# Statistics that read two of the image's bands from their working buffers, in three parts, and another order of the first pieces

## What was changed

The first two bands are loaded ahead of everything, and `bn_stats` reads the 12 image rows that lie in both as six groups of 512 elements from `x_band`: the 4 rows of band 0's second block row and the 8 rows of band 1. The image array on the host leaves these rows out, so 61 loads remain. The moments come in three parts (39 loads and the six band groups, 16 loads, 6 loads). GpSimd, and no longer VectorE, multiplies mean and rstd. K and Q of pieces 0 and 1 are projected, then the output bias, then V of both, then the first scores. `spread_q` goes block row by block row and waits for each row's piece by itself.

```diff
-STAT_LOADS = HEIGHT // STAT_ROWS
+BAND_ROWS = BLOCK + STRIP
+STAT_LOADS = (HEIGHT - BAND_ROWS) // STAT_ROWS
+BAND_GROUPS = BAND_ROWS * WIDTH // STAT_PIECE
-STAT_PARTS = (0, 3 * STAT_LOADS // 4, STAT_LOADS)
+STAT_PARTS = (0, STAT_LOADS - 22, STAT_LOADS - 6, STAT_LOADS)
+STAT_GROUPS = tuple(n * STAT_PIECES + (BAND_GROUPS if n else 0) for n in STAT_PARTS)
...
+            load_band(0)
+            load_band(1)
             for n in range(STAT_LOADS):
...
-            load_band(0)
-            load_band(1)
...
+            def average(part):
+                pe.wait_ge(avg_in, part + 1)
+                return nc.tensor.matmul(o_bank[:, 0:2], group_avg[:, part], moments[:, part],
+                                        start=part == 0, stop=part == PARTS_OF_STATS - 1)
+            for part in range(PARTS_OF_STATS - 1):
+                average(part)
             pe.wait_ge(stat_read, STAT_LOADS - 3)
             for m in range(WARM_UP):
                 nc.tensor.transpose(t_bank[:, 0:PARTS], ident[:], ident[:])
-            pe.wait_ge(avg_in, 2)
-            nc.tensor.matmul(o_bank[:, 0:2], group_avg[:, 1], moments[:, 1], start=False, stop=True).then_inc(avg_out, 1)
+            average(PARTS_OF_STATS - 1).then_inc(avg_out, 1)
...
                 pe.wait_ge(k_ready, at(n))
-                pe.wait_ge(q_biased, at(n))
+                if n > AHEAD:
+                    pe.wait_ge(q_biased, at(n))
...
-            for n in range(AHEAD):
-                if n == EARLY:
-                    scores(0, 0)
+            for n in range(EARLY):
                 project_k(n)
                 project_q(n)
-                if n == 0:
-                    project_bias()
+            project_bias()
+            for n in range(EARLY):
+                project_v(n)
+            scores(0, 0)
+            for n in range(EARLY, AHEAD):
+                project_k(n)
+                project_q(n)
                 project_v(n)
...
             nc.gpsimd.tensor_tensor(norm[:, 1:2], var_eps[:], minus_half[:], ALU.pow).then_inc(rstd_ready, 1)
+            pool.wait_ge(rstd_ready, 1)
+            nc.gpsimd.tensor_tensor(norm[:, 2:3], norm[:, 0:1], norm[:, 1:2], ALU.mult).then_inc(mean_ready, 1)
...
-                pool.wait_ge(q_biased, at(piece_seen(G, t * SPAN) + 1))
                 pool.wait_ge(s_made, at(2 * (J - 1)))
-                for g in range(HG):
-                    for r in range(2):
+                for r in range(2):
+                    pool.wait_ge(q_biased, at(piece_number(G + r, t * SPAN // PIECE) + 1))
+                    for g in range(HG):
...
+            band_parts = [x_band[:, 0].rearrange("p k (c b q) -> p (k c) b q", b=BAND_B, q=QB)[:, half * 32:(half + 1) * 32, 1]
+                          for half in range(2)]
+            band_parts += [x_band[:, 1].rearrange("p k n -> p (k n)")[:, k * STAT_PIECE:(k + 1) * STAT_PIECE] for k in range(4)]
+            for b in range(2):
+                dve.wait_ge(x_loaded[b], at(16))
+                for k in ((0, 1), (2, 3, 4, 5))[b]:
+                    nc.vector.bn_stats(stats[:, k, :], band_parts[k])
...
-            nc.vector.tensor_tensor(norm[:, 2:3], norm[:, 0:1], norm[:, 1:2], ALU.mult).then_inc(mean_ready, 1)
...
-            for n in range(AHEAD + 1):
+            for n in range(EARLY):
                 round_x(n)
                 split_x(n)
                 if n == 0:
                     dve.wait_ge(mean_seen, 1)
                     nc.vector.tensor_tensor(b_all[:], b_in[:], th_bank[:, 0:3 * HG], ALU.subtract).then_inc(bias_ready, 1)
-                if n == 1:
-                    ...
+            dve.wait_ge(out_bias_made, 1)
+            nc.vector.tensor_tensor(b_out[:], b_out[:], th_bank[:, 0:1], ALU.add).then_inc(out_bias_ready, 1)
+            keep_v(0)
+            round_x(2)
+            split_x(2)
+            keep_v(1)
+            add_bias(0, 0)
+            add_bias(0, 1)
+            round_x(3)
+            split_x(3)
+            keep_v(2)
```

More of the change, by code:

```diff
@@ L63 @@
 STAT_BUFS = 8
-STAT_LOADS = HEIGHT // STAT_ROWS
+BAND_ROWS = BLOCK + STRIP
+STAT_LOADS = (HEIGHT - BAND_ROWS) // STAT_ROWS
 STAT_PIECE = 512
 STAT_PIECES = STAT_ROWS * WIDTH // STAT_PIECE
-STAT_PARTS = (0, 3 * STAT_LOADS // 4, STAT_LOADS)
+BAND_GROUPS = BAND_ROWS * WIDTH // STAT_PIECE
+STAT_PARTS = (0, STAT_LOADS - 22, STAT_LOADS - 6, STAT_LOADS)
+STAT_GROUPS = tuple(n * STAT_PIECES + (BAND_GROUPS if n else 0) for n in STAT_PARTS)
+PARTS_OF_STATS = len(STAT_PARTS) - 1
 PT_OWN, PT_SHARED = 10, 6
@@ L95, in build @@
         ident = sb("ident", [PARTS, PARTS])
-        group_avg = sb("group_avg", [PARTS, 2, PARTS])
+        group_avg = sb("group_avg", [PARTS, PARTS_OF_STATS, PARTS])
         head_mask = sb("head_mask", [PARTS, 2])
         edge_block = sb("edge_block", [PARTS, 2])
-        moments = sb("moments", [PARTS, 2, 2])
+        moments = sb("moments", [PARTS, PARTS_OF_STATS, 2])
         var_eps = sb("var_eps", [PARTS, 1])
@@ L131, in build @@
         q_diag = sb("q_diag", [PARTS, 2, HG, 2, 4, 2 * QB])
-        stats = q_diag[:].rearrange("p j g r i q -> p (j g r i q)")[:, 0:STAT_LOADS * STAT_PIECES * 6].rearrange(
+        stats = q_diag[:].rearrange("p j g r i q -> p (j g r i q)")[:, 0:STAT_GROUPS[-1] * 6].rearrange(
             "p (a s) -> p a s", s=6)
@@ L324, in _ @@
             pe.wait_ge(tables_ready, 1)
-            pe.wait_ge(avg_in, 1)
-            nc.tensor.matmul(o_bank[:, 0:2], group_avg[:, 0], moments[:, 0], start=True, stop=False)
+            def average(part):
[4 more added lines that the diff above has]
+                average(part)
             pe.wait_ge(stat_read, STAT_LOADS - 3)
@@ L689, in _ @@
             nc.vector.memset(probs[:], 0.0)
-            def channel_statistics(part):
-                n0, n1 = STAT_PARTS[part:part + 2]
-                for n in range(n0, n1):
+            band_parts = [x_band[:, 0].rearrange("p k (c b q) -> p (k c) b q", b=BAND_B, q=QB)[:, half * 32:(half + 1) * 32, 1]
[5 more added lines that the diff above has]
+                    nc.vector.bn_stats(stats[:, k, :], band_parts[k])
+            for part in range(PARTS_OF_STATS):
+                for n in range(STAT_PARTS[part], STAT_PARTS[part + 1]):
                     buf_no = n % STAT_BUFS
@@ L696, in channel_statistics @@
                     for k in range(STAT_PIECES):
-                        ins = nc.vector.bn_stats(stats[:, n * STAT_PIECES + k, :],
+                        ins = nc.vector.bn_stats(stats[:, BAND_GROUPS + n * STAT_PIECES + k, :],
                                                  stat_in[:, buf_no, k * STAT_PIECE:(k + 1) * STAT_PIECE])
                     ins.then_inc(stat_read, 1)
-                dve.wait_ge(stat_read, n1)
+                dve.wait_ge(stat_read, STAT_PARTS[part + 1])
                 m = moments[:, part]
-                then(nc.vector.bn_aggr(m, stats[:, n0 * STAT_PIECES:n1 * STAT_PIECES].rearrange("p a s -> p (a s)")))
+                then(nc.vector.bn_aggr(m, stats[:, STAT_GROUPS[part]:STAT_GROUPS[part + 1]].rearrange("p a s -> p (a s)")))
                 then(nc.vector.tensor_tensor(var_eps[:], m[:, 0:1], m[:, 0:1], ALU.mult))
                 nc.vector.tensor_tensor(m[:, 1:2], m[:, 1:2], var_eps[:], ALU.add).then_inc(avg_in, 1)
-            for part in range(2):
-                channel_statistics(part)
             nc.vector.memset(k_all[:, :, 0].rearrange("p g b k -> p g (b k)"), 0.0)
@@ L850 @@
         "group_avg_d": np.ascontiguousarray(np.stack([
-            (group_of[:, None] == group_of[None, :]).astype(np.float32) * np.float32((n1 - n0) / STAT_LOADS / GROUP_CH)
-            for n0, n1 in zip(STAT_PARTS, STAT_PARTS[1:])], axis=1)),
+            (group_of[:, None] == group_of[None, :]).astype(np.float32) * np.float32((n1 - n0) / STAT_GROUPS[-1] / GROUP_CH)
+            for n0, n1 in zip(STAT_GROUPS, STAT_GROUPS[1:])], axis=1)),
         "head_mask_d": np.where(head_of[:, None] % 2 == np.arange(2)[None, :], np.float32(-SCALE), np.float32(0)),
@@ L870 @@
         b, part = divmod(core, CORES_PER_IMAGE)
+        others = np.delete(x[b], np.s_[part * OWN_ROWS:part * OWN_ROWS + BAND_ROWS], axis=1)
         edges = [BLOCKED if part == 0 else 0.0, BLOCKED if part == CORES_PER_IMAGE - 1 else 0.0]
@@ L874 @@
             "x_image_d": np.ascontiguousarray(
-                x[b].reshape(CH, STAT_LOADS, STAT_ROWS * WIDTH).transpose(1, 0, 2)),
+                others.reshape(CH, STAT_LOADS, STAT_ROWS * WIDTH).transpose(1, 0, 2)),
             "x_d": in_bands(padded[b, :, part * OWN_ROWS:(part + 1) * OWN_ROWS + 2 * BLOCK]),
```

## What the kernel has to compute

```python
def _gn(v, G=32, eps=1e-5):
    g = v.reshape(B_, G, C_ // G, H_, W_)
    m = jnp.mean(g, axis=(2, 3, 4), keepdims=True)
    s = jnp.var(g, axis=(2, 3, 4), keepdims=True)
    return ((g - m) / jnp.sqrt(s + eps)).reshape(v.shape)

proj = xt @ w_in.T + b_in                  # q, k, v of every token
...                                        # k, v: 3x3 blocks of 4x4 around each block
scores = jnp.einsum('bhvnqd,bhvnkd->bhvnqk', q, k) * scale + amask
attn = jax.nn.softmax(scores, axis=-1)
out = jnp.einsum('bhvnqk,bhvnkd->bhvnqd', attn, v)
...
out = out @ w_out.T + b_out
x = x + _L0_conv_ref(_gn(x), ...)
```

## The kernel as it stood

| | before |
|---|---|
| median of 3 runs | 855.05 us (853.53 to 856.03) |
| profiled execution, its own time | 857.73 us |
| its span, core 2 (the slowest) | 855.9 us |
| spans of the eight cores | 847.3 to 855.9 us |
| busy: PE, DVE, ACT, POOL | 727.2, 709.2, 699.7, 636.5 us |
| chain that ended last | PE 80%, issue 9%, DMA 3% |

### One profiled run, no edit

The page is one execution under the profiler, slowest core; times in us unless marked ns, Lnnn a source line. Parts: engine busy times, 40 slices in busy tenths (PEclk is TensorE's granted clock), DMA queues, the critical chain, the costliest instruction groups (busy, mean ns, idle before and its releaser), DMA issues.

```text
span 855.9 us, 43193 instructions; the slowest of 8 cores (847.3 to 855.9 us)
## 1 busy us (share of the span) xinstructions
PE 727.2 (85%) x16600; PEld 598.2 (70%) x16600; DVE 709.2 (83%) x3304; ACT 699.7 (82%) x2658; POOL 636.5 (74%) x1706
## 2 busy tenths in 40 slices
PE   0000079999999899999999999999999999999996
PEld 0000067888878788888888788788888888888875
DVE  5677968888888788888888888788888888888884
ACT  0000018899899799999999999999999999999995
POOL 6150015766778688888988888888888888888883
PEclk9999999999999999999999999999999999999999
DMA  8999955224323232333233323332333233223101
GB/s 257 321 330 333 322 155 165 57 60 116 105 51 108 86 101 56 102 101 100 56 102 103 101 57 101 92 101 52 105 102 90 65 105 102 53 53 92 30 17 51
DMA packets 44588, 97.45 MB, mean 114 GB/s; under 512 B 10208, under 2 KB 29152, under 8 KB 41312
## 3 DMA queue, kind: packets, MB, share of 16 engines
q1 hardware_dynamic: 42528, 94.54, 37.6%
q10 hardware_dynamic: 1856, 0.15, 0.2%
HBM read 52.18 MB, written 8.39 MB: 71 GB/s over the span
## 4 chain that ended last, share of the span: by engine, by line
PE 80%; issue 9%; DMA 3%; ACT 2%; ACTq 2%; POOL 2%; DVE 1%; POOLq 0%; DVEq 0%
PE s_bank L399 19%; PE t_bank L419 17%; PE o_bank L447 15%; PE kq_bank L349 12%; PE th_bank L419 6%; PE v_bank L374 6%; PE y_bank L459 5%; ACTq L501 2%; DMA bias_raw<-pce_d 2%; ACT probs L543 1%; POOL bias_all L610 1%; DMA bias_raw<-bias_raw 1%; ACT pt_sb L551 1%; DVE probs L752 0%; DVE o_parts L772 0%
## 5 line engine op out<-in xcount | busy, mean ns | idle before, releaser
L649 POOL TENSOR_SCALAR probs<-probs,inv_sum 128x144 f32<-128x144 f32 x1024 | 374.7, 385 | 95.1 <-DVE inv_sum L761 95.1
L543 ACT ACTIVATE probs<-probs,minus_max 128x144 f32<-128x144 f32 x1024 | 410.0, 408 | 0.5 <-DVE minus_max L752 0.4
L752 DVE CUSTOM_DVE_ANT_0 probs<-s_bank,bias_all 128x144 f32<-128x144 f32 x1024 | 253.2, 302 | 69.1 <-PE s_bank L399 66.5
L638 POOL TENSOR_TENSOR q_diag<-q_all,head_mask 128x128 f32<-128x128 f32 x512 | 200.8, 423 | 22.7 <-ACT q_all L532 22.7
L419 PE MATMUL t_bank<-ident,probs 128*128 128x128 f32 x1024 | 209.9, 287 | 5.9 <-DVE pt_sb L768 2.5
L543 ACT ACTIVATION_READ_ACCUMULATOR probs<-probs,minus_max 128x1 f32 x1024 | 199.0, 194 | 0.0
L399 PE MATMUL s_bank<-k_all,q_diag 64*32 64x144 f32 x8192 | 187.2, 289 | 7.1 <-issue 3.1
L768 DVE COPY pt_sb<-t_bank 128x512 f32<-128x512 f32 x256 | 174.9, 683 | 3.2 <-PE t_bank L419 3.2
L419 PEld LDWEIGHTS t_bank<-ident,probs 128*128 128x128 f32 x1024 | 115.8, 141 | 64.4 <-issue 48.7
L551 ACT ACTIVATE pt_sb<-th_bank 64x512 f32<-64x512 f32 x256 | 151.0, 590 | 10.0 <-PE t_bank L419 8.3
L399 PEld LDWEIGHTS s_bank<-k_all,q_diag 64*32 64x32 f32 x8192 | 110.4, 106 | 51.0 <-issue 29.6
(11 more groups left out here) (57 smaller groups left out, 691.3 us busy)
## 6 DMA issues: line engine op xcount, KB each, us to landing
k_all<-x_image_d SPq DMA_DIRECT2D x64, 512.0 KB, 11.4
v_all<-v_stage SPq DMA_DIRECT2D x288, 64.0 KB, 2.1
v_all<-v_all SPq DMA_DIRECT2D x98, 128.0 KB, 2.5
x_band<-x_d SPq DMA_DIRECT2D x9, 1024.0 KB, 5.8
y_strip<-x_own_d SPq DMA_DIRECT2D x8, 1024.0 KB, 6.3
out_d<-y_strip SPq DMA_DIRECT2D x7, 1024.0 KB, 5.1
v_all<-v_all SPq DMA_DIRECT2D x14, 160.0 KB, 2.7
out_d<-y_strip SPq DMA_DIRECT2D x1, 768.0 KB, 3.9
```

What stands on the lines that cost most here:

```text
L543: nc.scalar.activation(w, w, ACT.Exp, bias=minus_max[:, J % 2, n:n + 1], scale=-1.0, accum_out=row_sum[:, J % 2, n:n + 1]).then_inc(exp_do ...
L638: ins = nc.gpsimd.tensor_tensor(q_diag[:, J % 2, g, r].rearrange("p i (h q) -> p h i q", h=2), q.unsqueeze(1).to_broadcast([PARTS, 2, 4, QB]),
L649: nc.gpsimd.tensor_scalar(w, w, inv_sum[:, J % 2, n:n + 1], 1.0, ALU.mult, ALU.mult).then_inc(normed, 1)
L752: nc.vector.tensor_tensor_reduce(out=window(J % 2, i, r), in0=s_bank[r][:, WIN_KEYS * (i % 2):WIN_KEYS * (i % 2 + 1)].rearrange("p (c k) - ...
```

## Expected

Up to about 118 us the kernel was taken as DMA-bound, engines full at 332 GB/s. Terms +1.6 - 0.4 + 0.4 + 0.1 - 1.2 = +0.5 us gave 855.6 us, range 852.6 to 858.2 us.

## Measured

Change in run time: +0.49%.

| | before | after |
|---|---|---|
| median | 854.16 us | 859.17 us |
| ratio of the times, 95% interval | | 1.0049 (1.0035 to 1.0063) |
| spans of the eight cores, profiled execution | 847.3 to 855.9 us | 849.4 to 856.0 us |
| their mean | 850.3 us | 852.5 us |
| busy PE, DVE, ACT, POOL, slowest core | 727.2, 709.2, 699.7, 636.5 us | 723.3, 705.4, 699.1, 637.0 us |

A forecast was written before the change was run, and what follows sets the result against it.

The forecast's parts named there:

- 0.53 MB more stands ahead of the last load, +1.6 us: Statistics loading: three loads (1.57 MB) go, two bands (2.10 MB) now precede the last load, costing +1.6 us at 332 GB/s.
- 0.4 us at the start: Start of loading: a deeper DMA queue should give back about 0.4 us, marked as a guess.
- together +0.4 us: End of statistics: aggregation saves some 0.55 us, but transposes starting about 0.4 us later delay the last averaging matmul; net +0.4 us.
- moving them removes no wait: End of loading: bands issued at 104.04 us arrive while moments are combined, so moving them removes no wait.
- strongest way to slower: Opening: startup gives nothing back, clock sinks as before, warm-up holds the average a whole microsecond; +3.0 us, 858.1 us.
- The product of mean and rstd on GpSimd, +0.1 us.: After the moments: GpSimd's product of mean and rstd adds 0.1 us.
- The new order brings the scores about 0.5 us forward, and 1.2 us with the clock.: First pieces: first scores move from 127.57 to about 127.1 us; gain about 1.2 us if the clock stays up.
- The clock part: First scores: the shorter gap may keep up the clock, which sank to 0.89 over 130 to 140 us; gain then about 1.2 us.
- The attention behind is the same work.: Long attention after the opening: keeps TensorE busy with the same work; GpSimd waits shortened there are not its bound.

## Review

### Why the prediction was wrong

The forecast was 855.6 us, no change within 0.3%, with a range up to 858.2 us; the ratio measured was 1.0049, about 4.2 us more.

**The main cause.** The last averaging matmul stands in TensorE's queue behind 40 warm-up transposes that start three loads before the end of the statistics. After the change the last three loads pass in 3.64 us instead of 4.73 us (mean of the cores), and the transposes need 6.8 us. So the moments (the means and squares that this matmul averages), though ready 0.54 us sooner after the last load, wait 2.07 us for the matmul instead of 0.47 us; this wait is called the hold below. Letting the transposes start two loads earlier in the changed kernel, and nothing else, cut the hold to 0.11 us and the ratio to the kernel before from 1.0049 to 1.0016. The second cause is the bytes ahead of the last load: 1.0 to 1.5 us, near the forecast.

**"0.53 MB more stands ahead of the last load, +1.6 us, less 0.4 us at the start."** Right within the scatter. The last `bn_stats`, VectorE's reading of the last load, ended 1.43 us later, and 1.57 us later with the bands moved alone; the sum held 1.2 us. The guessed 0.4 us at the start cannot be told apart from the scatter of 0.4 us between executions. Two bands put ahead of all 64 loads cost 5.9 us at the first aggregation, and three loads fewer gave 4.4 us back. The Trainium skill ("DMA: Bandwidth & Descriptors", section "Two DMAs through the same engine are not ordered") says that nothing orders DMAs across the 16 engines. By that, the trace agrees: before, only 0.78 MB moved after the last statistics load had landed at 114.43 us (186 GB/s for 4 us, then 8 GB/s for 4 us), so 1.3 of the bands' 2.10 MB had already passed it on other engines. The windows of core 2 before (length, busy of each engine, clock, DMA share, GB/s):

```profile
114.43:118.43 4.00, 4.00 (x35) 3.96 (x35) 3.54 (x11) 0.00 (x0) 0.00 (x0) 1.00 0.55 186
118.43:122.43 4.00, 3.69 (x33) 3.45 (x31) 1.95 (x6) 0.73 (x2) 0.57 (x1) 1.00 0.02 8
```

**The transposes start 0.4 us later, and the shorter aggregation gains nothing behind them: "together +0.4 us".** This is the step that failed: the mechanism, the averaging matmul queued behind the transposes, was the right one, the size was not. Counted back from the end of the last `bn_stats`, the transposes started 1.09 us later, not 0.4 us. With the aggregation 0.54 us shorter, that is +1.60 us of hold less 0.54 us, +1.06 us. The prediction let VectorE leave the second aggregation late and allowed nothing for how fast the loads behind it then pass. In fact the end of the stage is VectorE's: 12 operations back to back, 1.20 us a load. And it has a second source, which the prediction ruled out with "moving them removes no wait": with the bands no longer queued behind, the last three loads passed in 4.0 us instead of 4.7 us. Moving the bands first, alone, raised the hold to 1.34 us; cutting the statistics into three parts, alone, raised it to 1.70 us. The prediction read the wait from core 2, where the matmul followed the moments after 0.09 us; four of the eight cores already waited 0.55 to 1.46 us before the change. Its strongest way to slower named a hold of a whole microsecond, at 858.1 us; the net effect was of that size, and the chance given to it was small. That sum does not come out either: even with the whole microsecond on top of the 0.4 us, the terms are 1.6 + 1.4 + 0.1 - 0.5, +2.6 us and not +3.0 us.

**"The product of mean and rstd on GpSimd, +0.1 us."** From the averaging matmul to the first projection: 3.39 us for 3.36. Nothing of weight.

**"The new order brings the scores about 0.5 us forward, and 1.2 us with the clock."** The first part held nearly (0.37 us), the second was too large (0.39 us in the mean for 0.7 us); together 0.76 us. The clock part was read from core 2, one of the four that had lost time there. The windows from 129 to 133 us show it; the last three numbers of a row are clock, DMA share and GB/s. Core 1 before:

```profile
129.00:133.00 4.00, 2.71 (x49) 2.48 (x50) 1.96 (x11) 1.04 (x3) 2.67 (x8) 1.00 0.42 106
```

Core 2 before:

```profile
129.00:133.00 4.00, 4.00 (x49) 3.55 (x48) 1.99 (x10) 3.04 (x11) 0.00 (x0) 0.61 0.28 69
```

Core 1 with the new order alone:

```profile
129.00:133.00 4.00, 4.00 (x87) 3.42 (x66) 3.26 (x15) 2.62 (x10) 0.24 (x1) 1.00 0.39 101
```

Core 2 was granted 0.61 of the clock, much of the stretch at the lower level of 1.2 GHz; core 1 kept 2.4 GHz. Both had stood idle 1.78 us before their first scores, as all eight cores had (1.76 to 1.79 us), so this wait alone does not say which core falls. But over the kernels it does matter. With the old order (the kernel before, the bands alone with 61 and with 64 loads, and the three parts with late and with early transposes) 20 of 40 cores took 3.59 us or more from the first scores to the first exponential, and exactly these show a clock of 0.63 to 0.77 in the 3 us from their scores on. With the new order (the change, the change with early transposes, and the order alone), where TensorE waits 0.8 us at most between the first projection and the first scores, all 24 cores took 3.10 to 3.13 us at a clock of 1.00. The new order alone measured a ratio of 0.9992.

**"The attention behind is the same work."** Right within what one execution shows: 719.7 us for 719.2 us from the first exponential to the end.

**What stays open.** The stretches of the profiled executions add to +1.75 us up to the first exponential, while the mean span over the timed executions rose by about 3.0 us (uncertain by 0.5 us, and by the step between chips besides) and the time, which is that of the slowest core, by 4.2 us. Some 0.8 us of the gap lies in the two executions that were profiled: the one before had a mean span 0.3 us above the mean of its kernel, the one after 0.5 us below. With the three parts alone the mean span also rose by about 1 us more than its stretches show. With parts and early transposes together the ratio was 0.9986 (0.9972 to 1.0001), which speaks against a cost of the parts of their own but does not rule out a small one. Why the slowest core lost about 1 us more than the mean is not shown. So the mis-sized steps explain 1.3 us of the 3.7 us by which the forecast was off; the rest is spread over these points.

### What to carry to other kernels

Filler work that keeps an engine warm stands in the same queue as the work behind it: its start must lie at least as far ahead of that work as the filler is long (here 6.8 us; started 4.5 us ahead of the moments it held them by 2.07 us, started 7.2 us ahead by 0.11 us), and whatever shortens the stretch between the two (finer parts, an emptier DMA queue) has to move the start along. Count bytes ahead of the last load, not bytes in all: leaving out 1.57 MB by putting 2.10 MB in front of it cost 1.0 to 1.5 us here. And a stage that is bound by DMA for 110 us can be bound by another engine in its last 5 us, as it was here by VectorE (12 `bn_stats` back to back, 7.21 us), just where the next engine waits for it.

### What the runs showed of the hardware

- Loads that leave in one queue do not pass in order over all the engines: in the kernel before, on core 2, about 1.3 MB of the 2.10 MB issued behind the last statistics load had moved before that load had landed. With nothing queued behind, the last three loads passed in 4.01 us (bands first, 61 loads) and 3.95 us (bands first, 64 loads); with the bands queued behind, in 4.73 us (the kernel before) and 4.45 us (only the order of the first pieces changed).
- The 40 transposes of 128x128 took 6.6 us in the mean in the kernel before (about 166 ns each), and the 12 right behind them 1.4 us by their weight loads (115 ns each), while the profile's row of the granted clock reads 1.00 over both. The first ones of the row are the slow ones: on core 2, 6 in the first 1.27 us, and 15 in the 2 us from 114 us on.
